# Diffusion-transformer block on eight cores: fewer scores ahead of the self-attention loop, maxima turned a step later, last queries begun inside it, both output products in one bank

## The chip, the cores and the metric

One Trainium2 chip, 8 cores, one program launched on all of them. A core has TensorE (PE, matmul, with its weight loads shown as PEld), VectorE (DVE), ScalarE (ACT), GpSimd (POOL) and SyncE (SP, which issues most DMAs), each with a queue of its own that it works through in order; semaphores tie them together. The metric is the device time in microseconds of the slowest core for one execution. Cores 0 to 3 lie on die 0, cores 4 to 7 on die 1.

## What is computed

Two layers on x of shape (2, 1024, 256), with a context of 64 rows and a condition vector. All arithmetic is float32. Cut to what matters:

```python
def L0(x, ctx, c):            # adaptive LN, 16 heads of 16, 64 context keys
    q = ada_ln(x, c) @ Wq + bq; k, v = split(ada_ln(ctx, c) @ Wkv + bkv)
    return x + softmax(q k^T / 4) v @ Wp + bp
def L1(x, u, t):
    xn = ada_ln(x, t)                       # ln1, aff1
    x = x + mha(xn, xn, xn, sa_*)           # self attention, 1024 keys
    x = x + mha(x, u, u, ca_*)              # cross attention, 64 keys
    xn = ada_ln(x, t)                       # ln2, aff2
    return x + gelu(xn @ ffn_w1 + b1) @ ffn_w2 + b2
out = L1(L0(x, ctx, cond), ctx, cond)
```

## The kernel before

Each core makes 256 rows of the output (`OWN`); four cores share a batch and each of them makes the keys and values of all 1024 tokens itself. Layer 0 and the projections of layer 1 run in two chunks of 512 tokens and fill the first 90 us or so. The change begins after them.

**Ahead of the loop.** Self attention goes over 4 groups of 4 heads (`NG`), with keys in 8 blocks of 128 (`TB`): 32 steps. For the softmax every row's maximum is needed first. A *unit* is one score matmul (`sa_scores`, L717: 128 queries of a head pair against 512 keys) and one maximum over its 512 columns on VectorE (`sa_maximum`, L1180). There are 64 units, 16 to a group. `EARLY` of them (24: units 0 to 23) are made ahead of the loop; units 24 and up are made inside it, two a step (`step_units`), until step 19. The tail of the units ahead of the loop (L814 to L824) has, behind each score, a matmul of `w_joint` = sa_ow x ca_qw (L818) or a clock-keeping matmul whose result nobody reads (`keep_clock`, L589). ScalarE copies `w_joint` out of its bank (L1423). VectorE adds the bias to the context values (`context_values(1)`, L1096) behind the maximum of unit 23, and the loop waits for that add, because it reads bank 4, into which the loop's first weights go.

**Score jobs.** Scores, turned maxima, turned rows and turned outputs pass through three PSUM banks (`J_BANKS`) in the order of a list `JOBS`, written out by hand: job j may start when job j-3 is taken (`next_job`, `sa_job_taken`). A step of the loop (L834) does, on TensorE: two weights matmuls (`sa_weights`, L731, with the maxima as an extra row, into `T_BANKS` 4 to 7), the step's scores, in odd steps the P x V products of the two steps `LAG` = 2 and 3 back (`sa_attend`, L741, 16 instructions), then what the step has besides: in steps 4, 12 and 20 (`TURN_MAX`) the transpose of the next group's maxima (L724), in step 21 the transpose of the core's own rows of x (`sa_turn_rows`, L759), in steps 15, 23 and 31 the transpose of a group's output (L750), in step 25 the transpose of the first half of the outputs (`attn`, L854), in step 29 one product of `project_attention` (L775). ScalarE makes the exponentials (L1445) and copies the outputs (L1430). VectorE joins the two halves of the maxima (L1186, step `TURN_MAX` - 1), copies the turned ones to `maxT_g` (L1193) and SP sends them by DMA as a row into `qm` (L336), for which the first weights of the group wait.

**DMA queue of SP.** Ahead of the loop SP issues, for each group g, the stacked keys of group g+2 for both chunks (`stack`, six DMAs), then the maximum row of group g.

**Behind the loop.** TensorE: the last P x V, the query product of rows 0 to 127 that reads x1 (`query_rows(0)`, L765), the transpose of the last output, `query_rows(1)`, two transposes of `attn` (L882), the eight products with `w_joint` (four need only the first half of `aT`), a `project_attention` product, four scores of three matmuls (L897), four more `project_attention` instructions, two transposes of the maxima (L914) with the first weights (L907), then the picks (L943, which add the maxima) and the other weights, with the sums of the first half (`sum_own(0)`, L922) after the third pair. Then `attend_own`, `sum_own(1)`, `attend_own(1)`, four clock-keeping matmuls, and the output product of each half of the rows (`project_own`, L874). VectorE: query low parts (L1242), maxima (L1249), two adds of the self attention's output onto x (L1255), reciprocals and products in three parts (L1259, L1262), then for each half the sum (L1267) and the layer norm's statistics; GpSimd takes the root. The feed-forward layer (L971, L981) ends the kernel. GpSimd meanwhile splits `ffn_w2` (L452 once the last score is there, L455 after the last P x V) and adds the biases to x (`add_rows`, L364).

Of the kernel before, what the change touches and what calls it, by code (L numbers as in the profile page):

```python
# [6 lines left out]
ALU = mybir.AluOpType  # L7
# [32 lines left out]
TURN_MAX, TURN_OUT = 4, 7  # L40
EARLY_TURN = 25
ROWS_TURN = 21
# [26 lines left out]
def build(nc, t, out):  # L69
    with ExitStack() as ctx:  # L70
# [68 lines left out]
        x2T, xh2 = w_kv0[:, 0, :].rearrange("p (d n) -> p d n", d=DB), w_kv0[:, 1, :].rearrange("p (i n) -> p i n", i=OB)  # L139
        w_joint = w_kv0[:, 0, :].rearrange("p (k n) -> p k n", k=DB)  # L140
# [20 lines left out]
        def bank(c, k):  # L161
# [36 lines left out]
        aT_full, aT_ready, so_full, own_biased, x2_ready = (  # L198
            sem("aT_full"), sem("aT_ready"), sem("so_full"), sem("own_biased"), sem("x2_ready"))
# [57 lines left out]
        def job_bank(job):  # L257
            return ps[:, J_BANKS[JOB[job] % len(J_BANKS)], :]
# [3 lines left out]
        SO_BANKS = tuple(J_BANKS[JOB["out", g] % len(J_BANKS)] for g in (1, NG - 1))  # L262
        FREE_BANKS = (J_BANKS[JOB["out", 2] % len(J_BANKS)], PV_BANK)

        def query_bank(i, o):
            return T_BANKS[2 * i + o]
# [8 lines left out]
        def _(sp):  # L275
# [69 lines left out]
        def _(pool):  # L345
# [119 lines left out]
        def _(pe):  # L465
# [297 lines left out]
            def query_part(i, o, w, rows, d, first=False, last=False):  # L763

                return nc.tensor.matmul(ps[:, query_bank(i, o), 0:P], w[:, d, o * P:(o + 1) * P],  # L765
                                        rows[:, d, i * P:(i + 1) * P], start=first, stop=last)

            def query_rows(i):
                for o in range(DB):
                    for d in range(DB):  # L770
                        query_part(i, o, w_ca[:, 0], x1T, d, first=(d == 0))

            def project_attention(d, i):

# [768 lines left out]
```

## Time and profile before

| | us |
|---|---|
| median of 3 runs | 187.79 |
| lowest, highest | 186.72, 189.1 |
| profiled execution, device time | 187.88 |
| its span on the slowest core (7) | 186.1 |
| spans of the other cores | 183.2 to 185.4 |

A timeline row reads: start, duration, engine, line, operation, output<-inputs, shapes, count; in brackets the engine's idle time just before and what ended it. The start is in us from the first instruction. A matmul's duration includes its modelled end, so a run of n matmuls is better read from start to start. A float32 matmul of this kernel appears as two instructions unless its operands are of the rounded type. PEld idle before a load shows a wait of TensorE as well.

### The profile page before, as it was taken

The page shows a single profiled execution, that of the slowest core. Times are in us where ns is not written, and L with a number is a line of the kernel's source. Part 1 is how long each engine was busy: PE and PEld are TensorE (multiplying, and loading weights), DVE is VectorE, ACT ScalarE, POOL GpSimd, SP SyncE. Part 2 cuts the span into 40 slices and gives each one's busy share as a digit, 9 for nine tenths or more (in the row PEclk, how much of TensorE's full clock was granted, in tenths as well). Part 3 has the DMA queues.
Part 4 walks back from the last instruction along what each step waited for, and adds up shares of the span by engine and source line. Part 5 has one row for each costly group of instructions (what it writes and reads, how often), then busy time and mean ns, then how long its engine had stood idle before and what let it go on. Part 6 is the DMA issues. An engine that isn't in the chain of part 4 may idle for free.

```text
span 186.1 us, 3117 instructions; the slowest of 8 cores (183.2 to 186.1 us)
## 1 busy us (share of the span) xinstructions
PE 173.9 (93%) x1195; PEld 117.9 (63%) x1195; DVE 110.9 (60%) x258; ACT 85.3 (46%) x177; POOL 41.5 (22%) x53
## 2 busy tenths in 40 slices
PE   6689979999899999999987999999899999999994
PEld 2244557667586685657865555655455598757993
DVE  2733997354343847757987978778720119294690
ACT  4003595613444335423303666765779731441730
POOL 1320578400000202006683310000400080205000
PEclk9999999999999999999999999999999999999999
DMA  4899767599000000588976336000000000000001
GB/s 100 264 289 340 264 151 163 188 291 224 7 0 4 0 2 0 137 208 196 210 169 157 100 129 224 2 6 0 0 4 0 2 5 0 0 0 4 0 0 56
DMA packets 7455, 18.12 MB, mean 97 GB/s; under 512 B 1456, under 2 KB 2064, under 8 KB 6928
## 3 DMA queue, kind: packets, MB, share of 16 engines
q1 hardware_dynamic: 7072, 15.76, 31.6%
q0 software_dynamic: 288, 2.10, 3.3%
q8 instruction: 9, 0.15, 0.4%
q10 hardware_dynamic: 80, 0.07, 0.1%
q14 instruction: 6, 0.05, 0.1%
HBM read 9.75 MB, written 0.26 MB: 54 GB/s over the span
## 4 chain that ended last, share of the span: by engine, by line
PE 80%; DVE 10%; DMA 4%; issue 2%; ACT 1%; SPq 0%; DVEq 0%
PE ps L741 8%; PE ps L731 8%; PE ps L717 8%; PE ps L504 6%; PE ps L516 6%; DMA w_ada<-in_w_ada 4%; PE ps L971 4%; PE ps L572 4%; PE ps L581 4%; DVE negmax_half L1180 4%; PE ps L981 3%; PE ps L498 2%; PE ps L562 2%; PE ps L545 2%; PE ps L765 2%
## 5 line engine op out<-in xcount | busy, mean ns | idle before, releaser
L1180 DVE TENSOR_REDUCE negmax_half<-ps 128x1 f32<-128x512 f32 x64 | 40.3, 682 | 11.0 <-PE ps L717 10.7
L1445 ACT ACTIVATE probs<-ps 128x512 f32<-128x512 f32 x64 | 33.3, 605 | 14.0 <-PE ps L731 13.8
L717 PE MATMUL ps<-ka,qm 96*128 96x512 f32 x64 | 25.1, 450 | 0.6 <-issue 0.4
L731 PE MATMUL ps<-qm,ka 97*128 97x512 f32 x64 | 21.2, 424 | 1.0 <-issue 1.0
L741 PE MATMUL ps<-probs,w_ada 128*32 128x256 f32 x256 | 17.1, 385 | 0.0
L717 PEld LDWEIGHTS ps<-ka,qm 96*128 96x128 f32 x64 | 12.0, 188 | 7.5 <-DVE negmax_half L1180 4.6
L350 POOL TENSOR_TENSOR rstd<-spread,minus_half 128x4 f32<-128x4 f32 (+1 forms) x6 | 5.2, 867 | 48.4 <-DVE spread L1024 39.2
L731 PEld LDWEIGHTS ps<-qm,ka 97*128 97x128 f32 x64 | 10.7, 189 | 6.9 <-issue 4.7
L1328 ACT ACTIVATE probs<-ps 128x512 f32<-128x512 f32 x16 | 8.5, 598 | 13.2 <-PE ps L537 13.2
L1042 DVE TENSOR_REDUCE negmax<-ps 128x16 f32<-128x1024 f32 x8 | 9.7, 1223 | 6.4 <-PE ps L516 6.1
L516 PE MATMUL ps<-kbd,qkT 128*128 128x512 f32 x48 | 12.1, 397 | 1.4 <-DVE qkT L1034 1.4
L516 PEld LDWEIGHTS ps<-kbd,qkT 128*128 128x128 f32 x48 | 8.7, 188 | 4.4 <-issue 2.7
L1318 ACT ACTIVATE qkT<-ps,small 128x512 fp32r<-128x512 f32 x8 | 5.5, 685 | 12.7 <-PE ps L504 12.7
L741 PEld LDWEIGHTS ps<-probs,w_ada 128*32 128x32 f32 x256 | 6.7, 109 | 7.2 <-ACT probs L1445 2.6
L364 POOL TENSOR_TENSOR x_tok<-x_tok,bc 128x512 f32<-128x512 f32 (+1 forms) x5 | 8.5, 1709 | 4.8 <-DVE x_tok L1255 4.2
L596 PE MATMUL ps<-xT 128*128 128x512 f32 x8 | 7.8, 1101 | 1.4 <-DVE xT L1100 1.4
L1312 ACT ACTIVATE xT<-ps,ada_b,ada_a 128x512 f32<-128x512 f32 x8 | 5.9, 773 | 5.7 <-PE ps L498 5.6
L1199 DVE RECIPROCAL rec_g<-ps 128x8 f32<-128x8 f32 x4 | 0.8, 207 | 12.3 <-PE ps L750 12.3
L581 PE MATMUL ps<-w_sa,xT 128*128 128x256 f32 x32 | 8.2, 382 | 0.0
L455 POOL TENSOR_TENSOR ka<-xh,qkT 128x2048 fp32r<-128x2048 f32 x1 | 4.5, 4517 | 15.4 <-PE ps L741 15.4
L425 POOL TENSOR_TENSOR w_ada<-w_ada,bc 128x256 f32<-128x256 f32 x8 | 5.7, 731 | 10.1 <-ACT w_ada L1339 10.1
L971 PE MATMUL ps<-w_kv,xT 128*128 128x128 f32 x64 | 7.6, 277 | 0.0
(173 smaller groups left out, 313.1 us busy)
## 6 DMA issues: line engine op xcount, KB each, us to landing
ka<-qkT SPq DMA_DIRECT2D x48, 128.0 KB, 2.4
w_ada<-in_w_ada SPq DMA_DIRECT2D x4, 512.0 KB, 8.5
qm<-probs SPq DMA_DIRECT2D x12, 128.0 KB, 2.3
x_tok<-in_x SPq DMA_DIRECT2D x2, 512.0 KB, 8.7
w_sa<-in_w_sa SPq DMA_DIRECT2D x1, 1024.0 KB, 14.7
w_ca<-in_w_ca SPq DMA_DIRECT2D x1, 1024.0 KB, 8.7
xT<-in_w POOLq DMA_DIRECT2D x1, 1024.0 KB, 6.2
xh<-in_w POOLq DMA_DIRECT2D x1, 1024.0 KB, 6.2
```

Source lines behind the costliest of these rows:

```text
L364: nc.gpsimd.tensor_tensor(rows, rows, bc[:, BROAD.index(name)].unsqueeze(1).to_broadcast([P, n, D]), ALU.add).then_inc(done, 1)
L504: last = nc.tensor.matmul(bank(c, 2 + o), w[:, d, o * P:(o + 1) * P], xT[:, d, c * CH:(c + 1) * CH], start=(d == 0), stop=(d == DB - 1))
L516: last = nc.tensor.matmul(bank(c, i % 2 * 2 + d), qkT[:, l, d, at:at + P], kbd[:, 0, r, d, :], start=(k == 0), stop=(k == len(PRODUCTS) - 1))
L581: last = nc.tensor.matmul(ps[:, SA_VALUE_BANKS[c][i // 2], i % 2 * D:(i % 2 + 1) * D], xT[:, d, at:at + P], w_sa[:, 2, d, :], start=(d == ...
L717: nc.tensor.matmul(job_bank(("scores", u)), qm[0:MAX_ROW, g, hp, s, i * P:(i + 1) * P], ka[0:MAX_ROW, 2 * g + s, h * CH:(h + 1) * CH], sta ...
L731: nc.tensor.matmul(ps[:, T_BANKS[u % len(T_BANKS)], :].rearrange("p (e n) -> p e n", e=2), ka[0:MAX_ROW + 1, 2 * g + s, kb * P:(kb + 1) * ...
L741: last = nc.tensor.matmul(ps[32 * j:32 * j + 32, PV_BANK, 0:OWN], v_grp[:, kb, g * HG + j, :], sa_probs[:, step % 4, j, :], start=(kb == 0 ...
L971: last = nc.tensor.matmul(ps[:, 2 * i + f // 4, f % 4 * P:(f % 4 + 1) * P], w_1[:, d, f * P:(f + 1) * P], x2T[:, d, i * P:(i + 1) * P], st ...
L1042: nc.vector.tensor_reduce(negmax[:, c, i, :], ps[:, k:k + 2, :].rearrange("p d (h k) -> p (d h) k", k=LK), AX.X, ALU.max, negate=True).the ...
L1180: nc.vector.tensor_reduce(negmax_half[:, h, g, n:n + 1], job_bank(("scores", u)), AX.X, ALU.max, negate=True).then_inc(sa_job_taken, 1)
L1328: nc.scalar.activation(probs[:, p, :], ps[:, WEIGHT_BANKS[c][p], :], ACT.Exp, scale=SCALE).then_inc(exp_done[c], 1)
L1445: nc.scalar.activation(to, ps[:, T_BANKS[u % len(T_BANKS)], :], ACT.Exp, scale=SCALE).then_inc(sa_exp_done, 1)
```

## The change

- `EARLY` goes from `FIRST + 8` to `FIRST + 6`: units 22 and 23 are made in the loop. Steps 2 and 3 (`CAUGHT_UP`) make three units each, so that from step 4 on the units stand where they stood. Two `keep_clock` matmuls fall away with them, since each of the two scores had one.
- VectorE's `context_values(1)` stands ahead of the maxima of units 17 and up.
- The maxima are joined in kb 3 as before (`JOIN_MAX`) and turned in kb 5 (was 4), on TensorE ahead of the step's P x V. The rows are turned in step 22 (was 21).
- SP sends the maximum row of group g between the two chunks of the stacked keys of group g+2, not behind both.
- `project_attention` is gone, with the two adds on VectorE (L1255) and their semaphores. The queries of rows 0 to 127 are begun in steps 28 and 30, in banks of their own (`query_early`: two products with x1, one with the first half of `aT`), and those of rows 128 to 255 around the last output's transpose; that transpose goes to T bank 4.
- The sums of cross attention are made after all weights; reciprocals and products go by halves of the rows (each product covers both banks of 128 columns), into `own_recips` and `own_out` in the space of `w_ada`. The self attention's output product (w_sa) and the cross attention's (w_ca) are summed in one bank for each half (`OWN_OUT_BANKS`), and VectorE adds the sum to x once.
- GpSimd adds the bias ca_ob once the rows have been turned, ahead of the second part of splitting `ffn_w2`.

```diff
-TURN_MAX, TURN_OUT = 4, 7
+JOIN_MAX, TURN_MAX, TURN_OUT = 3, 5, 7
-ROWS_TURN = 21
+ROWS_TURN = 22
+QUERY_STEPS = (28, 30)
...
-        EARLY = FIRST + 8
+        EARLY = FIRST + 6
+        CAUGHT_UP = (2, 3)
         def step_units(t):
-            return [u for u in (EARLY + 2 * t, EARLY + 2 * t + 1) if u < ALL_UNITS]
+            first = EARLY + 2 * t + sum(t > k for k in CAUGHT_UP)
+            return [u for u in range(first, first + 2 + (t in CAUGHT_UP)) if u < ALL_UNITS]
...
+            if job == ("out", NG - 1):
+                return ps[:, T_BANKS[0], :]
...
+        QUERY_BANKS = ((TURNED_BANK, J_BANKS[JOB["rows", 0] % len(J_BANKS)]), T_BANKS[2:4])
-        OWN_PV_BANKS, OWN_SUM_BANKS = (2, 0), (3, 1)
+        OWN_PV_BANKS, OWN_SUM_BANKS, OWN_OUT_BANKS = (0, 1), (2, 3), T_BANKS[2:4]
...
-                    for c in range(NC):
-                        stack(c, range(g + 2, g + 3), k_high, k_low)
+                    stack(0, range(g + 2, g + 3), k_high, k_low)
                 sp.wait_ge(sa_job_taken, JOB["maxima", g] + 1)
                 sp.dma_start(to, maxT_g[0:UNITS, g % 2, :].bitcast(F32)).then_inc(sa_max_in[g % 2], 16)
+                if g + 2 < NG:
+                    stack(1, range(g + 2, g + 3), k_high, k_low)
...
+            pool.wait_ge(sa_job_full, JOB["rows", 0] + 1)
+            add_rows("L1_xcond_ca_ob", 0, OB, own_biased)
             pool.wait_ge(ffn_split, 1)
             pool.wait_ge(sa_pv_done, NG * TB)
             nc.gpsimd.tensor_tensor(w_2_parts[1], w_2, w_2_parts[0].bitcast(F32), ALU.subtract).then_inc(ffn_split, 1)
-            pool.wait_ge(x2_ready, OB)
-            add_rows("L1_xcond_ca_ob", 0, OB, own_biased)
...
+            def query_early(i, o):
+                for d in range(DB):
+                    query_part(i, o, w_ca[:, 0], x1T, d, first=(d == 0))
+                query_part(i, o, w_joint, aT, 0)
...
+                    if kb == TURN_MAX and g + 1 < NG:
+                        sa_turn_maxima(g + 1)
                     if step > LAG and step % ATTENDED == ATTENDED - 1:
                         for earlier in range(step - LAG - 1, step - LAG - 1 + ATTENDED):
                             sa_attend(earlier)
-                    if kb == TURN_MAX and g + 1 < NG:
-                        sa_turn_maxima(g + 1)
...
-                    if step == EARLY_TURN + 4:
+                    if step in QUERY_STEPS:
                         pe.wait_ge(aT_ready, 1)
-                        project_attention(0, 0)
+                        pe.wait_ge(sa_job_taken, JOB["rows", 0] + 1)
+                        query_early(0, QUERY_STEPS.index(step))
...
-            query_rows(0)
+            query_part(1, 0, w_ca[:, 0], x1T, 0, first=True)
+            query_part(1, 0, w_ca[:, 0], x1T, 1)
             sa_turn_out(NG - 1)
-            query_rows(1)
+            query_part(1, 0, w_joint, aT, 0)
+            query_early(1, 1)
...
-            for i in range(OB):
-                for o in range(DB):
-                    query_part(i, o, w_joint, aT, 0)
...
-            project_attention(1, 0).then_inc(so_full, 1)
...
-            for d in range(DB):
-                last = project_attention(d, 1)
-            last.then_inc(so_full, 1)
...
-                if u == 2:
-                    sum_own(0)
+            sum_own(0)
             attend_own(0)
             sum_own(1)
             attend_own(1)
-            keep_clock(4, 7)
-            for i in range(OB):
-                pe.wait_ge(cout_ready, i + 2)
-                project_own(w_ca[:, 3], aT, i, 4 + i, co_full)
+            for i in range(OB):
+                project_own(w_sa[:, 3], aT, i, first=True)
+            for i in range(OB):
+                pe.wait_ge(cout_ready, i + 1)
+                project_own(w_ca[:, 3], own_out, i, last=True).then_inc(co_full, 1)
...
+            context_values(1)
             for u in range(FIRST + 1, EARLY):
                 sa_maximum(u)
-            context_values(1)
...
-            dve.wait_ge(own_biased, 1)
-            for i in range(OB):
-                dve.wait_ge(so_full, i + 1)
-                nc.vector.tensor_tensor(x_tok[:, i], ps[:, SO_BANKS[i], 0:D], x_tok[:, i], ALU.add).then_inc(x2_ready, 1)
-            for n, (d, first, last) in enumerate(((0, 0, OB), (1, 0, 1), (1, 1, 2))):
...
+            for d in range(DB):
                 dve.wait_ge(csum_full, d + 1)
+                nc.vector.reciprocal(own_recips[:, d, 0:P], ps[:, OWN_SUM_BANKS[d], 0:P]).then_inc(crec_done, 1)
+            for i in range(OB):
+                own = slice(i * P, (i + 1) * P)
+                if i > 0:
+                    for d in range(DB):
+                        nc.vector.reciprocal(own_recips[:, d, own], ps[:, OWN_SUM_BANKS[d], own]).then_inc(crec_done, 1)
+                dve.wait_ge(crec_done, DB * (i + 1))
+                dve.wait_ge(cpv_full, DB)
+                nc.vector.tensor_tensor(own_out[:, :, own], ps[:, OWN_PV_BANKS[0]:OWN_PV_BANKS[1] + 1, own],
+                                        own_recips[:, :, own], ALU.mult).then_inc(cout_ready, 1)
```

## Rows read from the trace of the kernel before

**Rows 1.** The page, part 1: busy time and share of each engine.
```profile
PE 173.9 (93%) x1195; PEld 117.9 (63%) x1195; DVE 110.9 (60%) x258; ACT 85.3 (46%) x177; POOL 41.5 (22%) x53
```
**Rows 2.** Timeline around the loop's start, start and duration in us first.
```profile
94.30 1.03 PE L491 MATMUL ps<-w_ca,ctxT 128*128 128x256 f32 x4
...
95.31 0.78 SPq L336 DMA_DIRECT2D qm<-maxT_g  x1
...
95.59 4.56 DVE L1180 TENSOR_REDUCE negmax_half<-ps 128x1 f32<-128x512 f32 x7 [0.76 <-PE ps L717]
...
98.03 0.60 ACT L1423 ACTIVATE w_kv<-ps 128x512 f32<-128x512 f32 x1 [5.54 <-PE ps L818]
...
100.06 0.41 DVE L1096 TENSOR_TENSOR vtx<-ps,bc 128x256 f32<-128x256 f32 x1
100.58 0.70 PE L731 MATMUL ps<-qm,ka 97*128 97x512 f32 x2 [0.99 <-issue]
...
101.55 4.87 DVE L1180 TENSOR_REDUCE negmax_half<-ps 128x1 f32<-128x512 f32 x8 [1.07 <-PE ps L717]
```
**Rows 3.** Timeline of steps 4 to 8: weights of steps 4, 6 and 8, maximum row.
```profile
106.11 0.73 PE L731 MATMUL ps<-qm,ka 97*128 97x512 f32 x2
...
108.62 13.99 SPq L336 DMA_DIRECT2D qm<-maxT_g  x2
...
109.89 0.73 PE L731 MATMUL ps<-qm,ka 97*128 97x512 f32 x2
...
110.75 0.53 POOL L448 DMA_DIRECT2D xh<-in_w  x1 [6.98 <-DMA qm<-maxT_g]
...
113.07 0.73 PE L731 MATMUL ps<-qm,ka 97*128 97x512 f32 x2
```
**Rows 4.** Timeline of steps 20 and 29.
```profile
132.15 1.89 POOL L452 CAST qkT<-xh 128x2048 fp32r<-128x2048 f32 x1 [20.87 <-PE ps L717]
...
133.27 0.78 DVE L1186 TENSOR_TENSOR negmax_g<-negmax_half 128x8 f32<-128x8 f32 x1
...
134.21 0.27 PE L724 MATMUL ps<-small,negmax_g 128*8 128x128 f32 x1 [0.54 <-DVE negmax_g L1186]
...
145.26 0.70 PE L775 MATMUL ps<-w_sa,w_p 128*128 128x256 f32 x2
```
**Rows 5.** Waits from 132.9 to 149.3: total us, times, longest.
```profile
PEld ps L731 <- ACT probs L1445: 0.7, 2, 0.4
```
**Rows 6.** Grouped lines, same stretch: count, busy us, mean ns, idle before.
```profile
L1445 ACT ACTIVATE probs<-ps 128x512 f32<-128x512 f32 x24 | 12.5, 611 | 3.1 <-PE ps L731 3.1
```
**Rows 7.** Timeline from the last P x V to the first pick.
```profile
149.18 1.16 PE L765 MATMUL ps<-w_kv,w_ca 128*128 128x128 f32 x8
149.32 0.38 ACT L1430 ACTIVATE pv_sb<-ps 128x256 f32<-128x256 f32 x1 [0.96 <-PE ps L741]
...
150.18 0.38 PE L750 MATMUL ps<-small,pv_sb 128*128 128x128 f32 x2
...
151.52 1.95 PE L765 MATMUL ps<-w_p,w_kv 128*128 128x128 f32 x16
...
153.74 2.98 PE L897 MATMUL ps<-kbd,qoT 128*128 128x512 f32 x12
...
156.56 1.02 PE L775 MATMUL ps<-w_sa,w_p 128*128 128x256 f32 x4
...
158.95 0.19 PEld L943 LDWEIGHTS ps<-maxT,pick 128*128 128x128 f32 x1
```
**Rows 8.** Timeline of VectorE, reciprocals and products.
```profile
161.82 1.76 DVE L1259 RECIPROCAL w_q<-ps 128x256 f32<-128x256 f32 x1 [3.71 <-PE ps L922]
...
163.61 0.42 DVE L1262 TENSOR_TENSOR w_p<-ps,w_q 128x256 f32<-128x256 f32 x1
...
165.14 0.94 DVE L1259 RECIPROCAL w_q<-ps 128x128 f32<-128x128 f32 x1
166.12 0.29 DVE L1262 TENSOR_TENSOR w_p<-ps,w_q 128x128 f32<-128x128 f32 x1
```

More of the change, by code:

```diff
@@ L139, in build @@
         x2T, xh2 = w_kv0[:, 0, :].rearrange("p (d n) -> p d n", d=DB), w_kv0[:, 1, :].rearrange("p (i n) -> p i n", i=OB)
+        own_recips, own_out = (w_ada[:, n, 0, :].rearrange("p (d n) -> p d n", d=DB) for n in (0, 1))
         w_joint = w_kv0[:, 0, :].rearrange("p (k n) -> p k n", k=DB)
@@ L763, in query_part @@
             def query_part(i, o, w, rows, d, first=False, last=False):
-                return nc.tensor.matmul(ps[:, query_bank(i, o), 0:P], w[:, d, o * P:(o + 1) * P],
+                return nc.tensor.matmul(ps[:, QUERY_BANKS[i][o], 0:P], w[:, d, o * P:(o + 1) * P],
                                         rows[:, d, i * P:(i + 1) * P], start=first, stop=last)
-            def query_rows(i):
-                for o in range(DB):
-                    for d in range(DB):
-                        query_part(i, o, w_ca[:, 0], x1T, d, first=(d == 0))
-            def project_attention(d, i):
-                return nc.tensor.matmul(ps[:, SO_BANKS[i], 0:D], aT[:, d, i * P:(i + 1) * P], w_sa[:, 3, d, :],
-                                        start=(d == 0), stop=(d == DB - 1))
+            def query_early(i, o):
+                for d in range(DB):
+                    query_part(i, o, w_ca[:, 0], x1T, d, first=(d == 0))
+                query_part(i, o, w_joint, aT, 0)
             pe.wait_ge(x1_ready[1], 2)
@@ L853, in _ @@
                         for i in range(OB):
-                            last = nc.tensor.transpose(ps[:, SO_BANKS[0], i * P:(i + 1) * P], attn[:, i, 0:P], ident)
+                            last = nc.tensor.transpose(ps[:, TURNED_BANK, i * P:(i + 1) * P], attn[:, i, 0:P], ident)
                         last.then_inc(aT_full, 1)
-                    if step == EARLY_TURN + 4:
+                    if step in QUERY_STEPS:
                         pe.wait_ge(aT_ready, 1)
-                        project_attention(0, 0)
+                        pe.wait_ge(sa_job_taken, JOB["rows", 0] + 1)
+                        query_early(0, QUERY_STEPS.index(step))
             for step in range(NG * TB - LAG, NG * TB):
                 sa_attend(step)
-            pe.wait_ge(sa_job_taken, JOB["rows", 0] + 1)
             pe.wait_ge(sa_exp_done, 2 * NG * TB)
-            query_rows(0)
+            query_part(1, 0, w_ca[:, 0], x1T, 0, first=True)
+            query_part(1, 0, w_ca[:, 0], x1T, 1)
             sa_turn_out(NG - 1)
@@ L870, in turn_own, with project_own @@
                 last.then_inc(done, 1)
-            def project_own(w, src, i, k, done):
+            def project_own(w, src, i, first=False, last=False):
                 for d in range(DB):
-                    last = nc.tensor.matmul(ps[:, k, 0:D], src[:, d, i * P:(i + 1) * P], w[:, d, :],
-                                            start=(d == 0), stop=(d == DB - 1))
-                last.then_inc(done, 1)
-            query_rows(1)
+                    done = nc.tensor.matmul(ps[:, OWN_OUT_BANKS[i], 0:D], src[:, d, i * P:(i + 1) * P], w[:, d, :],
+                                            start=(first and d == 0), stop=(last and d == DB - 1))
+                return done
+            query_part(1, 0, w_joint, aT, 0)
+            query_early(1, 1)
             pe.wait_ge(sa_job_taken, len(JOBS))
@@ L1227, in _ @@
                         sa_maximum(u)
-                    if kb == TURN_MAX - 1 and g + 1 < NG:
+                    if kb == JOIN_MAX and g + 1 < NG:
                         sa_join_maxima(g + 1)
@@ L1251, in _ @@
                                             AX.X, ALU.max, negate=True).then_inc(cmax_done, 1)
-            dve.wait_ge(own_biased, 1)
+            for d in range(DB):
+                dve.wait_ge(csum_full, d + 1)
+                nc.vector.reciprocal(own_recips[:, d, 0:P], ps[:, OWN_SUM_BANKS[d], 0:P]).then_inc(crec_done, 1)
             for i in range(OB):
-                dve.wait_ge(so_full, i + 1)
-                nc.vector.tensor_tensor(x_tok[:, i], ps[:, SO_BANKS[i], 0:D], x_tok[:, i], ALU.add).then_inc(x2_ready, 1)
-            for n, (d, first, last) in enumerate(((0, 0, OB), (1, 0, 1), (1, 1, 2))):
-                own = slice(first * P, last * P)
-                dve.wait_ge(csum_full, d + 1)
-                nc.vector.reciprocal(attn[:, d, own], ps[:, OWN_SUM_BANKS[d], own]).then_inc(crec_done, 1)
-                dve.wait_ge(crec_done, n + 1)
-                dve.wait_ge(cpv_full, d + 1)
-                nc.vector.tensor_tensor(aT[:, d, own], ps[:, OWN_PV_BANKS[d], own], attn[:, d, own],
-                                        ALU.mult).then_inc(cout_ready, 1)
+                own = slice(i * P, (i + 1) * P)
[6 more added lines that the diff above has]
+                                        own_recips[:, :, own], ALU.mult).then_inc(cout_ready, 1)
             dve.wait_ge(own_biased, 2)
@@ L1266, in own_sum @@
                 dve.wait_ge(co_full, i + 1)
-                nc.vector.tensor_tensor(x_tok[:, i], ps[:, 4 + i, 0:D], x_tok[:, i], ALU.add).then_inc(ln2_step[i], 1)
+                nc.vector.tensor_tensor(x_tok[:, i], ps[:, OWN_OUT_BANKS[i], 0:D], x_tok[:, i], ALU.add).then_inc(ln2_step[i], 1)
             def own_stats(i):
```

20 lines of the change are left out of this document (7 added, 13 removed).

## The prediction

> **What bounds the kernel now.** I read the page's busy shares first, then the timeline, stage by stage, from the last scores ahead of the self-attention loop to the feed-forward layer, and the waits and the grouped lines for the loop's last third. TensorE is busy 93% of the span [rows 1], so time goes only where its instructions go, or where it stands still for another engine. VectorE is busy 60% of the span, so it isn't the bound of the whole, but it is in one stretch.
>
> Three places matter. **(a) The start of the loop.** The loop's first weights matmul starts at 100.58, 0.11 us after VectorE's `vtx` add has ended (100.06 + 0.41), and that add was queued behind seven maxima that end at 100.15 [rows 2]. The maxima of the first steps then run without a gap: eight in 4.87 us from 101.55, 0.61 each, and a score can't start until the bank used three jobs before it is taken. **(b) The turns of the maxima in steps 4, 12 and 20.** Two steps take 3.18 us from weights to weights (109.89 to 113.07), but the two with the turn take 3.78 (106.11 to 109.89) [rows 3]: the turned bank takes a place in the ring of three score banks, with only two scores behind the maxima. **(c) The stretch behind the loop**, a strict chain: from the first query product at 149.18 to the first pick matmul at 158.95 [rows 7], then the reciprocals [rows 8]. Nothing there lies beside other steps; what is taken off is earned.
>
> **Part 1: two scores fewer ahead of the loop, `vtx` add moved forward.** TensorE loses two scores and two clock-keeping matmuls (0.23 us each). The add now stands before the maxima: L491 ends at 95.33 and VectorE was idle for 0.76 us before 95.59 [rows 2], so it runs from 95.4 to 95.8, mostly in idle time; the maxima, 0.61 each once behind, are level again by the fifth. The loop then waits for the joint copy on ScalarE (ends 98.63), one clock-keeping matmul follows, and the weights can start near 99.13: 1.45 us earlier. The maximum row's DMA is issued at 95.31; one of the same kind lands 2.13 us after its issue (108.62 to 110.75 [rows 3]), so by 97.5, and is no bound. Its place ahead of the second half of the stack DMAs moves three DMA issues behind it; the keys that these carry are first read in step 8 (group 2) and step 16 (group 3), over 10 us later. No cost.
>
> But the two scores aren't gone, they are in steps 2 and 3. VectorE must make ten maxima in the loop instead of eight: first one at 99.13 + 0.97 (the distance of before, 100.58 to 101.55) = 100.10, then 10 x 0.605 gives 106.15 where before it was 101.55 + 4.87 = 106.42. So of 1.45 us about **0.25** stays. Bounds: 0 (VectorE never level) to 1.2 (if maxima weren't the bound).
>
> **Part 2: turn of the maxima a step later.** In step 5 the turn lies behind four scores; it waits for the maximum of the second of them only. From VectorE's distances that is some 2.2 us after the weights of step 4 begin, where the products P x V start anyway at 2.18; the transpose itself costs 0.12, the wait 0.1. So 3.4 in place of 3.78, **0.35** for group 2. In group 1 VectorE comes in with the backlog of part 1 and I take **0.25**. Bounds for each: 0 and 0.6 (3.78 - 3.18).
>
> In group 3 (step 20) there are no scores left. TensorE turned the maxima at 134.21 after 0.54 us idle, because the join took 0.78 us, to 134.05 [rows 4]; it ended together with GpSimd's cast (132.15 + 1.89 = 134.04). Now the step-21 weights (0.47) stand ahead of the turn, so the P x V products start 0.5 sooner. The Trainium skill, "SBUF — State Buffer", section "SBUF: two separate sides", has a rule for this: GpSimd and a VectorE instruction with two SBUF inputs exclude each other for a whole instruction. By that rule the join ends at the cast's end again, and the trace agrees: the two ends lie 0.01 us apart. Without the rule the turn would follow at 133.9 and the sum would be 185.3.
>
> **Part 3: queries begun in steps 28 and 30.** Added to the loop: 2 x 3 products of two instructions each; eight such take 1.16 us [rows 7], 0.14 each, so 0.75 per step with the change of operands, 1.5 in all. Removed: L775 in step 29, 0.7 us [rows 4]. So +0.8 of TensorE work. Half is covered: before, the weights of this third stood waiting for ScalarE's exponentials, 0.7 us in two places of about 0.4 [rows 5], and I count one of them as cover. ScalarE has 24 exponentials, 12.5 us, and idles 3.1 before them for weights [rows 6], so it is near but not the bound. Net +0.4, against the 0.5 from group 3: **0.1** gained up to the end of the last P x V. Bounds: loss of 0.8 (no cover), gain of 0.5 (all covered). `add_rows` on GpSimd moves to step 22, 1.3 us beside nothing that needs it. The queued subtraction behind it waits for the loop's end anyway.
>
> **Part 4: behind the loop.** Take 149.18 as T. The transposes of the last outputs came at T+1.00 behind eight query instructions; now four (0.58), and ScalarE's copy `pv_sb` ends at T+0.52 [rows 7], so T+0.62: 0.38 gained. Of the 16 product instructions from 151.52 the eight that need no last half are now done ahead of the output's second transposes; the other eight wait for ScalarE's copy instead (0.65 after those transposes where it was 1.13): 0.48. The score products thus start at T+3.7 (before 153.74 = T+4.56). The two instructions L775 between lay in a wait already. Behind the scores the four L775 from 156.56 held the next transpose back 0.86; without them VectorE's fourth maximum is the bound (0.73 behind the last scores), which returns 0.12: 0.74. Together **1.6** at the first pick (158.95).
>
> **Part 5: sums later, output products in one bank.** `sum_own(0)` moves behind the last picks: the first reciprocal, at 161.82 = 2.87 after the first pick, comes at about 3.2. VectorE then has four reciprocals of 128 columns at 0.94 and two products of 256 at 0.42: 4.6 us. Before: 1.76 + 2 x 0.94 and 0.42 + 2 x 0.29: 4.6 too, from 161.82 to 166.41 [rows 8]. Rows 0 to 127 are done earlier, but `own_sum(0)` stands behind the second product in VectorE's queue in both kernels, so only the end counts: **0.3 lost**. The eight instructions of the w_sa product (four L775 took 0.86, so 1.7 us) take the place of four clock-keeping matmuls and run on TensorE under the reciprocals, and the first w_ca product ends near 7.2 after the first pick; VectorE is free at 7.8. Hidden; if the reciprocals were no cover it would cost 1.7. The two adds L1255 leave VectorE before the reciprocals, where it was idle: nothing. The feed-forward layer is unchanged.
>
> **Sum.** 0.25 + 0.25 + 0.35 + 0.1 + 1.6 - 0.3 = 2.25. The profiled run took 187.88 with a span of 186.1; the median of the runs is 187.79, as good as the same. 187.8 - 2.2 = **185.6**.
>
> **Rivals.**
> - *Early start kept in full*: maxima don't hold the loop, 1.45 instead of 0.25: 184.4. Against it: eight maxima without a gap in steps 0 to 3 [rows 2]. For it: only 0.61 per maximum and two scores of 0.23. Chance 0.12.
> - *Query products paid in full*: 1.5 in steps 28 and 30 on the path and the cover gone: loss of 0.8 in place of a gain of 0.1, 186.5. For it: TensorE at 93%. Against: the two stalls of 0.4 [rows 5]. Chance 0.15.
> - *The maximum row lands too late, slower than before*. The turn is a step later, so the DMA is too: before it landed 2.3 us ahead of step 8 (110.75 against 113.07 [rows 3]), now some 0.8, then 1.2 and 1.5 for groups 2 and 3. A landing of L us costs 3 x (L - 2.13) - 3.5; it eats the 2.2 from L = 4.0 on. At 5 us: 5.1 lost, 190.7. Against it: the DMA stands ahead of the stack's, not behind. Chance 0.05.
> - *The turn still holds the ring* (part 2 gives nothing): 186.2. Chance 0.1.
>
> The forecast itself has 0.58, with 184.8 to 186.4. A measurement of this kernel tells about 2% from no change (runs from 186.72 to 189.1). Faster by over 2% means under 184.0: the first rival with a little more, and the upper bounds of part 2: 0.14. Slower by over 2%, above 191.5, only the late row: 0.03, and I keep 0.04. Within: 0.82. The range takes in the first two rivals with their spread: 184.0 to 187.2.
>
> **What would show it.** In the profile after: first L731 product near 99.1 and the maximum of unit 31 ending near 106.1; no turn between steps 4 and 5; two-step periods of 3.4 with a turn; no wait of the weights of steps 8, 16 and 24 for a DMA; last P x V about 0.95 earlier; 8.1 us from the first query product to the first pick where there were 9.8; reciprocals of 0.94 x4 and `own_sum(0)` about 7.9 after the first pick. It is wrong if TensorE waits for `aT` in step 28 (its copy would end near 142.5), if the first pick distance stays above 9, or if the w_ca product of the first rows comes after 7.8.

## The result and the profile after

| | before | changed |
|---|---|---|
| median, us (17 runs each) | 188.18 | 186.05 |
| ratio, 95% interval | | 0.9899 [0.9874, 0.9924] |
| profiled execution, us | 187.88 | 185.42 |
| its span on the slowest core | 186.1 | 183.6 |

The kernel is 1.0% faster, 1.9 us of 188.2 (1.4 to 2.4 by the interval). The medians count all 17 runs; the ratio leaves out the executions that fell in a slower state, with a lower granted clock on some cores. The forecast was 185.6, 2.2 us less than before.

```profile
span 183.6 us, 3102 instructions; the slowest of 8 cores (181.4 to 183.6 us)
...
PE 171.4 (93%) x1189; PEld 117.1 (64%) x1189; DVE 110.0 (60%) x256; ACT 85.2 (46%) x177; POOL 41.3 (22%) x53
```

TensorE's share is the same as in [rows 1], since its busy time fell by 2.5 us and so did the span: the shares say nothing of where the time went.

The profiled cores start the stage in question at different times, so all that follows is told as a distance from one landmark, **M**: the start of VectorE's copy of group 0's turned maxima. Up to M the two kernels do the same. On the cores of before M lies between 91.7 and 94.6, and the slowest core is one where it is late; 0.8 of the 2.5 us of span lies ahead of M and isn't due to the change. In the kernel before (core 7):

```profile
94.57 0.27 DVE L1193 CAST maxT_g<-ps 8x128 fp32r<-8x128 f32 x1
```

In the timeline of the changed kernel (core 3), from M to the first steps of the loop:

```profile
93.76 0.27 DVE L1185 CAST maxT_g<-ps 8x128 fp32r<-8x128 f32 x1
...
94.62 0.42 DVE L1088 TENSOR_TENSOR vtx<-ps,bc 128x256 f32<-128x256 f32 x1 [0.60 <-PE ps L494]
...
94.96 3.18 DVE L1172 TENSOR_REDUCE negmax_half<-ps 128x1 f32<-128x512 f32 x5
...
97.87 0.50 PE L592 MATMUL ps<-ka,pick 96*128 96x512 f32 x1 [0.22 <-ACT w_kv L1415]
98.21 0.68 PE L734 MATMUL ps<-qm,ka 97*128 97x512 f32 x2
...
99.17 6.07 DVE L1172 TENSOR_REDUCE negmax_half<-ps 128x1 f32<-128x512 f32 x10 [1.02 <-PE ps L720]
```

The add ran in what was idle time, the loop starts at M+4.45 (before: 100.58 - 94.57 = 6.01), and yet VectorE stands idle for 1.02 us ahead of its first maximum in the loop, as it did in [rows 2] (1.07). Ten maxima then run without a gap and end at M+11.48, against M+11.85.

The turn of group 1, steps 4 to 8:

```profile
104.93 0.73 PE L734 MATMUL ps<-qm,ka 97*128 97x512 f32 x2
...
107.28 0.27 PE L727 MATMUL ps<-small,negmax_g 128*8 128x128 f32 x1
...
108.48 0.73 PE L734 MATMUL ps<-qm,ka 97*128 97x512 f32 x2
...
108.63 0.70 SPq L337 DMA_DIRECT2D qm<-maxT_g  x1
...
110.77 0.53 POOL L451 DMA_DIRECT2D xh<-in_w  x1 [11.40 <-DMA qm<-maxT_g]
...
111.67 0.73 PE L734 MATMUL ps<-qm,ka 97*128 97x512 f32 x2
```

Two steps with a turn take 3.55 (104.93 to 108.48) where [rows 3] had 3.78. Against the 3.18 of two steps without a turn that is 0.37, 0.12 for the transpose and 0.25 for its wait. The maximum row still lands 2.14 after its issue, and 0.9 us ahead of the weights of step 8. Group 3's turn and the steps with the queries:

```profile
130.53 1.89 POOL L455 CAST qkT<-xh 128x2048 fp32r<-128x2048 f32 x1 [19.23 <-PE ps L720]
...
131.65 0.79 DVE L1178 TENSOR_TENSOR negmax_g<-negmax_half 128x8 f32<-128x8 f32 x1
...
132.59 0.27 PE L727 MATMUL ps<-small,negmax_g 128*8 128x128 f32 x1
...
140.97 0.73 PE L734 MATMUL ps<-qm,ka 97*128 97x512 f32 x2
...
141.54 0.61 PE L768 MATMUL ps<-w_kv,w_ca 128*128 128x128 f32 x4
...
142.77 1.07 PE L744 MATMUL ps<-probs,w_ada 128*32 128x256 f32 x16
```

The join is as long as in [rows 4] and ends with GpSimd's cast again (132.44 and 132.42). Steps 28 and 29 take 1.80 from weights to P x V (140.97 to 142.77). The two steps before them, which have four weights matmuls and no queries, take 1.11 (138.86 to 139.97), so the six query instructions are 0.69.

Behind the loop:

```profile
147.93 0.71 PE L768 MATMUL ps<-w_kv,w_ca 128*128 128x128 f32 x4
...
148.60 0.41 PE L753 MATMUL ps<-small,pv_sb 128*128 128x128 f32 x2
...
150.40 1.16 PE L768 MATMUL ps<-w_p,w_kv 128*128 128x128 f32 x8 [0.26 <-ACT w_p L1446]
...
151.82 3.00 PE L894 MATMUL ps<-kbd,qoT 128*128 128x512 f32 x12 [0.27 <-DVE qoT L1234]
...
156.32 0.19 PEld L935 LDWEIGHTS ps<-maxT,pick 128*128 128x128 f32 x1
...
159.62 1.82 DVE L1246 RECIPROCAL w_ada<-ps 128x128 f32<-128x128 f32 x2 [4.07 <-PE ps L915]
...
161.82 1.76 DVE L1251 RECIPROCAL w_ada<-ps 128x128 f32<-128x128 f32 x2
...
163.62 0.42 DVE L1254 TENSOR_TENSOR w_ada<-ps,w_ada 128x256 f32<-128x256 f32 x1
163.96 0.41 DVE L1259 TENSOR_TENSOR x_tok<-ps,x_tok 128x256 f32<-128x256 f32 x1
```

From the first query product to the first pick it is 8.39 us where [rows 7] gave 9.77. The first reciprocal comes 3.30 after the pick, where [rows 8] gave 2.87. In these rows the pick is its weight load, as in [rows 7]; from here on "the pick" is its matmul, which starts 0.11 us later, so 3.30 becomes 3.19 and 2.87 becomes 2.76.

These distances repeat closely: over the eight cores of a profiled execution, and over two executions, each lies within 0.05 us of its mean. Means of the eight cores (a join is VectorE's joining of the two halves of the maxima, `own_sum(0)` its add of the summed products of rows 0 to 127 onto x):

| us | before | changed |
|---|---|---|
| first weights of the loop | M+6.01 | M+4.45 |
| join of group 1 (all maxima of steps 0 to 3 done) | M+11.89 | M+11.51 |
| join of group 2 | M+25.20 | M+24.61 |
| join of group 3 | M+38.69 | M+37.87 |
| last P x V ends | M+54.68 | M+54.22 |
| from there to the first score product | 4.49 | 3.82 |
| from there to the first pick | 9.81 | 8.43 |
| first pick to own_sum(0) | 7.46 | 7.53 |
| first pick to the first feed-forward product (L971, now L963) | 10.99 | 11.17 |

Differences down the table: 0.38 at the start, 0.21 and 0.23 at the turns of groups 1 and 2, then 0.36 **lost** between the join of group 3 and the last P x V, 1.38 gained behind it, 0.18 lost after the pick. In all 1.66 us, within the interval of the ratio. Of the 0.18, 0.07 lies ahead of `own_sum(0)` and 0.11 between it and the feed-forward layer; why the latter grew no run shows.

The 0.36 can be followed further by where P x V starts (means of the eight cores). In steps 26 and 27 it starts at M+47.40 before and at M+46.19 in the changed kernel, 1.21 sooner, so the turn of group 3 (with the turn of the rows) gained 0.39 on top of the join's 0.82. The queries and what they replaced then lost 0.75.

### The profile page after: what moved, and what is told of

It reads as the page before. It is cut to its first block, busy times and chain, and to the rows that moved or that the text cites. A ratio compares the mean times of both kernels' runs of the same rounds, so it can differ in the third digit from the quotient of the medians.

```text
span 183.6 us, 3102 instructions; the slowest of 8 cores (181.4 to 183.6 us)
## 1 busy us (share of the span) xinstructions
PE 171.4 (93%) x1189; PEld 117.1 (64%) x1189; DVE 110.0 (60%) x256; ACT 85.2 (46%) x177; POOL 41.3 (22%) x53
## 4 chain that ended last, share of the span: by engine, by line
PE 80%; DVE 11%; DMA 4%; issue 2%; ACT 1%; SPq 0%; DVEq 0%
PE ps L744 9%; PE ps L734 8%; PE ps L720 7%; PE ps L507 7%; PE ps L519 6%; DVE negmax_half L1172 5%; PE ps L963 4%; PE ps L575 4%; DMA w_ada<-in_w_ada 4%; PE ps L584 4%; PE ps L973 3%; PE ps L501 2%; PE ps L565 2%; PE ps L548 2%; PE ps L768 2%; PE ps L536 2%
## 5 line engine op out<-in xcount | busy, mean ns | idle before, releaser
L599 PE MATMUL ps<-xT 128*128 128x512 f32 x8 | 6.8, 977 | 1.4 <-DVE xT L1092 1.4
L963 PE MATMUL ps<-w_kv,xT 128*128 128x128 f32 x64 | 7.6, 277 | 0.0
L575 PE MATMUL ps<-w_p,outT 128*128 128x256 f32 x32 | 7.6, 385 | 0.0
```

The lines of the kernel that those rows point to most:

```text
L575: last = nc.tensor.matmul(bank(c, 2 + i // 2)[:, i % 2 * D:(i % 2 + 1) * D], outT[:, d, at:at + P], w_p0[:, d, :], start=(d == 0), stop=(d ...
L963: last = nc.tensor.matmul(ps[:, 2 * i + f // 4, f % 4 * P:(f % 4 + 1) * P], w_1[:, d, f * P:(f + 1) * P], x2T[:, d, i * P:(i + 1) * P], st ...
```

## The experiments

Each was timed beside the kernel before on its chip; "the changed kernel" is the first of them. Distances are means of the eight cores unless said otherwise.

**The changed kernel, repeated.** No edit.

> The changed kernel unaltered, the yardstick for the others on this chip. Distances are taken from the end of nothing but one landmark, the start of VectorE's copy of group 0's turned maxima (M): first weights of the loop M+4.45, unit 31's maximum ends M+11.48, weights of step 20 at M+37.56, first query product behind the loop M+54.17, first pick 8.39 after it. Ratio to the kernel before 0.990.

Ratio 0.9915 [0.9881, 0.9949], 186.67 us; M+4.45, join of group 1 at M+11.51, last P x V at M+54.23, pick 8.42: the yardstick holds.

**All 24 units ahead of the loop again.**

```diff
-        EARLY = FIRST + 6
-        CAUGHT_UP = (2, 3)
+        EARLY = FIRST + 8
+        CAUGHT_UP = ()
```

> The changed kernel with all 24 units ahead of the loop again (no step of three units), the bias add on VectorE still ahead of the maxima. Theory (maxima are the bound through step 3, and the two units moved into the loop put 1.0 us of idle time into VectorE's row of maxima at the loop's start): the loop starts 0.45 later, at M+4.9, yet unit 31's maximum ends near M+10.8, 0.7 us EARLIER than in the changed kernel, and the time is 0.5 to 0.7 us lower. Rival (what counts is when TensorE enters the loop): unit 31 at M+11.9 and 0.4 us slower than the changed kernel.

Ratio 0.9851 [0.9800, 0.9901], 185.85 us, 0.8 less than the changed kernel. First weights at M+4.87, later by 0.42, but the join of group 1 at M+10.67, earlier by 0.84; the last P x V at M+53.37, earlier by 0.86. Core 1's timeline, with M at 95.15:

```profile
96.35 4.38 DVE L1172 TENSOR_REDUCE negmax_half<-ps 128x1 f32<-128x512 f32 x7
...
100.02 0.63 PE L734 MATMUL ps<-qm,ka 97*128 97x512 f32 x2
...
100.92 4.87 DVE L1172 TENSOR_REDUCE negmax_half<-ps 128x1 f32<-128x512 f32 x8 [0.19 <-PE ps L720]
```

The idle time before the first maximum in the loop is 0.19 in place of 1.02. The two scores ahead of the loop were what VectorE had to do while TensorE made the first weights. Moving them into the loop starts the loop sooner and ends its first steps later: that edit, the first in the change's name, costs 0.84 us by distance. By time the two intervals, 0.9800 to 0.9901 and 0.9881 to 0.9949, overlap a little.

**The add ahead of the maxima, alone, in the kernel before.**

```diff
+            context_values(1)
             for u in range(FIRST + 1, EARLY):
                 sa_maximum(u)
-            context_values(1)
```

> The kernel before with one part of the change alone: VectorE's bias add of the context values ahead of the maxima of units 17 and up instead of behind unit 23. Theory: this add was the whole of the wait at the loop's start; first weights at M+4.9 instead of M+6.01, unit 31 at M+10.8 instead of M+11.85, about 1.0 us off the kernel's time (ratio 0.994 to 0.995). Rival (the loop's start waits for something else, the joint copy or the maximum row's DMA, with the add only ending last by chance): less than 0.3 us.

Ratio 0.9935 [0.9904, 0.9966]. First weights at M+4.87, join of group 1 at M+10.68 (before: 11.89), last P x V at M+53.49 (before: 54.68). One moved instruction of 0.41 us takes off 1.2. In [rows 2] VectorE spends 1.40 us between its early maxima and the first in the loop (100.15 to 101.55), 0.32 of it in the rest of the add and 1.07 idle; here only idle time is left, 0.18 (core 1):

```profile
100.51 4.87 DVE L1180 TENSOR_REDUCE negmax_half<-ps 128x1 f32<-128x512 f32 x8 [0.18 <-PE ps L717]
```

So part 1 of the change is a gain of 1.2 and a loss of 0.84.

**Maxima turned in steps 4, 12 and 20 again.**

```diff
-JOIN_MAX, TURN_MAX, TURN_OUT = 3, 5, 7
+JOIN_MAX, TURN_MAX, TURN_OUT = 3, 4, 7
```

> The changed kernel with the maxima turned in steps 4, 12 and 20 again (still ahead of any P x V). Theory (a turn with two scores behind the maxima holds the ring of three banks; in group 3 the weights of step 21 no longer hide the join): two-step periods with a turn back from 3.55 to 3.78 in groups 1 and 2, the first P x V after step 20 0.45 later relative to the step's weights; in all 0.9 us slower than the changed kernel. Rival (order of turn and P x V is what mattered, or the turn is worth nothing): within 0.2 us of it.

Ratio 0.9953 [0.9926, 0.9980], 187.59 us, 0.9 more than the changed kernel. (It ran on another chip, on which the kernel before took 188.38 against 188.37.) Join of group 2 at M+24.85 (+0.24), of group 3 at M+38.33 (+0.46), last P x V at M+55.17 (+0.94). The first two turns are worth 0.23 each, the third 0.48.

**Maxima turned another step later.**

```diff
-JOIN_MAX, TURN_MAX, TURN_OUT = 3, 5, 7
+JOIN_MAX, TURN_MAX, TURN_OUT = 3, 6, 7
```

> The changed kernel with the turn one step later still, in steps 6, 14 and 22. In the changed kernel the maximum row lands 2.14 us after its issue and 0.9 us ahead of the weights of step 8. Theory (the DMA row has its point of decision there): the row is issued about 2 us later, the weights of steps 8 and 16 wait for it 1.0 to 1.5 us each, those of step 24 less; 2 to 4 us slower than the changed kernel. Rival (landing faster or weights covered by other work of TensorE): under 0.7 us slower.

189.25 us, ratio 1.0011 [0.9977, 1.0046]: the whole gain is gone. On seven cores the last P x V ends at M+56.0 to M+56.3, 1.9 later than in the changed kernel. TensorE idles there for 0.85 to 1.19 us until the row lands for step 8, and for 0.2 or less in step 16, where the theory had 1.0 to 1.5 for each. On core 7, in this execution of 192.99 us, the last P x V ends at M+60.4:

```profile
112.09 0.70 SPq L337 DMA_DIRECT2D qm<-maxT_g  x1
...
115.74 0.50 PEld L734 LDWEIGHTS ps<-qm,ka 97*128 97x128 f32 x2 [2.80 <-DMA qm<-maxT_g]
```

The row landed 3.65 us after its issue there (2.2 to 2.5 on the others); why, no run shows. Busy time by stretches of that core (TensorE, its weight loads, VectorE, ScalarE, GpSimd, granted clock, DMA share, GB/s) shows what followed:

```profile
112.00:115.70 3.70, 1.42 (x17) 0.53 (x17) 1.25 (x3) 0.30 (x1) 0.00 (x0) 0.97 0.38 92
115.70:119.20 3.50, 3.46 (x8) 2.51 (x8) 1.35 (x3) 1.95 (x4) 0.53 (x1) 0.50 0.58 180
```

After the wait of 2.8 us, in a stretch in which TensorE had been busy for 1.42 of 3.70 us, its granted clock was 0.50, the 1.2 GHz level, and about 3 us more went there (its last P x V is over 4 us behind the other cores', of which 1.1 to 1.5 is the longer wait: 2.80 against 1.3 to 1.7 of idle weight loads). The slower rival of the forecast, a row that lands too late, is real one step further on, at a smaller price than it named.

**GpSimd's cast held until group 3's maxima are turned.**

```diff
-            pool.wait_ge(sa_job_full, JOB["scores", ALL_UNITS - 1] + 1)
+            pool.wait_ge(sa_job_full, JOB["maxima", NG - 1] + 1)
             nc.gpsimd.tensor_copy(w_2_parts[0], w_2).then_inc(ffn_split, 1)
```

> The changed kernel with GpSimd's cast of ffn_w2 held until group 3's maxima have been turned (it then runs from about step 21 on). Theory (the join of group 3 took 0.79 us only because GpSimd and a VectorE instruction with two SBUF inputs exclude each other): the join takes 0.2 or less, the turn follows the four weights without a wait, 0.2 to 0.3 us sooner. Rival (the join is long for a reason of its own, its wait for the last maximum): still 0.7 to 0.8, nothing gained.

Ratio 0.9900 [0.9866, 0.9935], not to be told from the yardstick by time. By distance: join 0.17 long instead of 0.79, turn 0.23 sooner, last P x V at M+54.00 (0.23 sooner), on all eight cores. Core 5:

```profile
133.05 0.17 DVE L1178 TENSOR_TENSOR negmax_g<-negmax_half 128x8 f32<-128x8 f32 x1
...
134.16 1.89 POOL L455 CAST qkT<-xh 128x2048 fp32r<-128x2048 f32 x1 [21.45 <-PE ps L727]
```

The join has two SBUF inputs, and it was long only while GpSimd's cast ran. This is what the rule of the Trainium skill ("SBUF — State Buffer", section "SBUF: two separate sides") says, and here it has a price of 0.23 us.

**sum_own(0) back behind the third pair of picks.**

```diff
                 last.then_inc(cst_full, 1)
-            sum_own(0)
+                if u == 2:
+                    sum_own(0)
```

> The changed kernel with sum_own(0) back behind the third pair of picks. Theory (one chain of reciprocals on VectorE, whose second member waits for the second sum): the first reciprocal starts 0.4 sooner, but the last exponentials come about 0.6 later and with them the second sum; own_sum(0) 0.3 to 0.8 later than the changed kernel's 7.64 after the first pick. Rival (only the first reciprocal's start counts): 0.3 sooner.

Ratio 0.9952 [0.9920, 0.9984]. First reciprocal 2.76 after the pick (changed: 3.19), own_sum(0) 8.34 after it (7.53), so 0.81 lost, as much as at the first feed-forward product (11.98 against 11.17). Core 1, with the pick at 156.95:

```profile
159.70 0.96 DVE L1247 RECIPROCAL w_ada<-ps 128x128 f32<-128x128 f32 x1 [3.63 <-PE ps L915]
...
161.82 0.96 DVE L1247 RECIPROCAL w_ada<-ps 128x128 f32<-128x128 f32 x1 [1.16 <-PE ps L915]
```

The second reciprocal waits 1.16 us for the second sum. With reciprocals by halves of the rows, the late sum is needed for the first half already; the later place of the first sum is what makes that order good.

**The self attention's output product left out.**

```diff
             for i in range(OB):
-                project_own(w_sa[:, 3], aT, i, first=True)
+                pass
             for i in range(OB):
                 pe.wait_ge(cout_ready, i + 1)
-                project_own(w_ca[:, 3], own_out, i, last=True).then_inc(co_full, 1)
+                project_own(w_ca[:, 3], own_out, i, first=True, last=True).then_inc(co_full, 1)
```

> The changed kernel without the self attention's output product (the eight instructions of w_sa before the w_ca ones are left out, so x lacks that term). Theory (they lie under the reciprocals, VectorE's second product sets the end): own_sum(0) stays 7.64 after the first pick within 0.1, time unchanged within 0.2 us. Rival (TensorE is the bound there): 1.0 us or more off.

Ratio 0.9953 [0.9921, 0.9985] against 0.9915 [0.9881, 0.9949]: eight instructions fewer and by the ratios 0.7 us **more** than the changed kernel, which neither theory had. The intervals overlap, so the kernel was run again with a new pair of theories.

> The changed kernel without the self attention's output product, once more, since the profile of the first look was of no use and its time was, if anything, longer than the changed kernel's (ratio 0.9953 to the kernel before, against 0.9915). Theory A (the product is hidden and nothing else): own_sum(0) 7.5 after the first pick, ratio 0.990 to 0.992. Theory B (the product hides nothing but keeps TensorE busy; without it some cores show a lower granted clock for a stretch behind it, and the feed-forward layer there takes 1 to 2 us longer on those cores): same distances up to own_sum(0) on every core, a granted clock under 1.00 in the last 20 us of one or more cores, ratio 0.994 to 0.997.

Ratio 0.9961 [0.9928, 0.9994], 0.9 us more than the yardstick's 0.9915. The product is hidden: on all eight cores own_sum(0) comes 7.53 after the pick, just as with it. But the first feed-forward product comes 11.17 after the pick on five cores, and 13.80, 12.66 and 12.64 on cores 3, 5 and 7. Core 3 by stretches (columns as above), and TensorE's output products there:

```profile
160.00:165.00 5.00, 3.88 (x44) 2.29 (x42) 3.44 (x5) 3.01 (x5) 0.00 (x0) 1.00 0.00 0
165.00:170.00 5.00, 4.01 (x9) 3.17 (x10) 3.41 (x11) 0.00 (x0) 0.91 (x2) 0.57 0.00 0
```

```profile
163.86 1.13 PE L874 MATMUL ps<-w_ca,w_ada 128*128 128x256 f32 x4 [1.11 <-DVE w_ada L1254]
165.99 2.08 PE L874 MATMUL ps<-w_ca,w_ada 128*128 128x256 f32 x4 [1.00 <-DVE w_ada L1254]
```

TensorE idled 1.11 and 1.00 us in close succession, then its granted clock was 0.57 on average (between its levels of 1.2 and 2.4 GHz), and these four instructions took 2.08 instead of 1.13. The other cores have the same two idle times; cores 5 and 7 lost their clock behind them too, the other five did not. So such gaps can cost the clock and need not, and what decides it is not shown. All this is one execution, at 189.99 us the longest of its twelve. The timed runs behind the ratios bear it out: a core's mean granted clock was 0.975 or less in 9 of 136 records without the product and in none of 216 with it.

**Clock-keeping matmuls in its place.**

```diff
-            for i in range(OB):
-                project_own(w_sa[:, 3], aT, i, first=True)
+            keep_clock(8, OWN_OUT_BANKS[1])
...
-                project_own(w_ca[:, 3], own_out, i, last=True).then_inc(co_full, 1)
+                project_own(w_ca[:, 3], own_out, i, first=True, last=True).then_inc(co_full, 1)
```

> As before this one, the self attention's output product is left out (so x lacks it), but eight clock-keeping matmuls stand in its place, about as long (8 x 0.22 = 1.8 us). Theory B: no lower granted clock in the tail, ratio back at that of the changed kernel, 0.990 to 0.992. Theory A: no difference between this and the one without the filler.

Ratio 0.9903 [0.9873, 0.9932], 186.51 us, like the changed kernel, and the granted clock reads 1.00 on all eight cores from 155 to 175. Core 3:

```profile
160.00:165.00 5.00, 5.00 (x47) 3.17 (x45) 4.04 (x6) 2.38 (x4) 0.00 (x0) 1.00 0.00 0
```

TensorE is busy throughout where it had been for 3.88 of 5, and no core's mean granted clock is 0.975 or less in the 80 records behind this ratio. So the product does a second job. The Trainium skill, "TensorE: Matmul & The Clock Gate", section "What's actually happening" in Part 1, has the clock as throttled by default and released by activity; the rows agree.

**Queries of rows 0 to 127 behind the loop.**

```diff
-QUERY_STEPS = (28, 30)
+QUERY_STEPS = ()
...
             sa_turn_out(NG - 1)
+            query_early(0, 0)
+            query_early(0, 1)
```

> The changed kernel with the queries of rows 0 to 127 made behind the loop, after the last output's transpose, none in steps 28 and 30. Theory (0.87 us each on TensorE in the loop, of which 0.36 lay under waits for ScalarE; behind the loop the same 12 instructions of 0.136 delay the second transposes by 1.6): last P x V at about M+52.9 instead of M+54.23, first score product 5.3 to 5.4 behind it instead of 3.82; 0.2 us slower in all, so the place of the queries hardly matters. Rival (the loop's last steps are ScalarE's, queries there are free): last P x V stays, 1.5 us slower.

Ratio 0.9906 [0.9869, 0.9943]. Last P x V at M+53.03 (1.20 sooner), first score product 5.14 behind it (1.32 later), pick 9.74 (1.32 later). In all 0.1 slower by distance; the theory had 0.2. Core 6, the weights and P x V of steps 26 and 27, then 28 and 29 (which still wait for ScalarE), then 30 and 31:

```profile
139.55 1.18 PE L734 MATMUL ps<-qm,ka 97*128 97x512 f32 x4
...
140.66 1.07 PE L744 MATMUL ps<-probs,w_ada 128*32 128x256 f32 x16
...
141.66 1.36 PE L734 MATMUL ps<-qm,ka 97*128 97x512 f32 x4
142.51 0.19 PEld L734 LDWEIGHTS ps<-qm,ka 97*128 97x128 f32 x1 [0.30 <-ACT probs L1441]
...
142.95 1.07 PE L744 MATMUL ps<-probs,w_ada 128*32 128x256 f32 x16
...
143.95 1.19 PE L734 MATMUL ps<-qm,ka 97*128 97x512 f32 x4
...
145.07 1.07 PE L744 MATMUL ps<-probs,w_ada 128*32 128x256 f32 x16
```

From weights to P x V the three pairs take 1.11, 1.29 and 1.12; with queries the last two took 1.80 each. So a query group is 0.69 of TensorE (1.80 - 1.11), and of the 1.38 us of the two groups 1.20 is paid and 0.18 lies in ScalarE's wait.

**Both gains together.** All 24 units ahead of the loop and the cast held back (the edits of the second and the seventh experiment shown above).

> The changed kernel with all 24 units ahead of the loop (as in the second experiment) and GpSimd's cast held until group 3's maxima are turned (as in the seventh). Theory (the two gains lie in different stretches and add): group 1's join at M+10.67, group 3's turn 0.24 sooner, last P x V at M+53.1; 1.1 us off the changed kernel's time, ratio 0.984 to 0.985. Rival (the second gain falls into a wait of ScalarE): M+53.35 and 0.986.

185.69 us, ratio 0.9869 [0.9825, 0.9913]. Join of group 1 at M+10.68, last P x V at M+53.16, 1.07 sooner than the changed kernel: the gains add. By time it can't be told from the 24 units alone (0.9851), by distance it is 0.21 better. It is faster than the kernel before; against the changed kernel that is shown by distance alone, since the intervals of the ratios overlap.

## Why the prediction was right, and where it was off

The direction, the size (2.2 forecast; 1.9 by the ratio, 1.66 by distances) and the range held. One sign that the forecast named did not come: the last P x V is 0.46 earlier, not 0.95. Term by term:

| term | forecast | measured |
|---|---|---|
| part 1, start of the loop | 0.25 | 0.38 |
| part 2, group 1's turn | 0.25 | 0.21 |
| part 2, group 2's turn | 0.35 | 0.23 |
| group 3's turn and queries in the loop | +0.1 | -0.36 |
| behind the loop, to the first pick | 1.6 | 1.38 |
| sums, reciprocals, output products | -0.3 | -0.18 |
| sum | 2.25 | 1.66 |

- **Part 1** held in mechanism: first weights at M+4.45 (forecast 99.13, which is M+4.56), ten maxima at 0.61 as the bound. The forecast put the lost 1.2 us of the early start down to the maxima as the bound. It didn't see that the idle time ahead of those maxima was of the change's own making, and that leaving the units where they were would have been better. The idle time of 1.07 stood in [rows 2]; what was missing was the question what could fill it.
- **Part 2** held for groups 1 and 2, the second a third smaller than forecast: the wait of the turn for its bank is 0.25 and not 0.1. In group 3 the turn earned 0.39 between the two kernels and 0.48 by the run with the turn in step 20 (forecast 0.5), and the join was blocked by the cast as said.
- **Part 3 is the step that failed in size**: "Net +0.4". Measured, it is 0.75: 1.38 of queries, less 0.35 for the removed L775, less 0.28 of waits for ScalarE. In the kernel before (core 7):

```profile
142.97 1.36 PE L731 MATMUL ps<-qm,ka 97*128 97x512 f32 x4
...
144.26 1.07 PE L741 MATMUL ps<-probs,w_ada 128*32 128x256 f32 x16
...
145.61 1.27 PE L731 MATMUL ps<-qm,ka 97*128 97x512 f32 x4
...
146.81 1.07 PE L741 MATMUL ps<-probs,w_ada 128*32 128x256 f32 x16
```

The removed L775 was taken at 0.7, the duration in [rows 4], which includes the modelled end of the matmul; from its start at 145.26 to the next weights at 145.61 it is 0.35. The cover was taken as one stall of 0.4 from the idle times of the weight loads in [rows 5]; but from weights to P x V steps 28 and 29 take 1.29 and steps 30 and 31 1.20, against 1.11 without a wait, so the waits held 0.18 and 0.10. The query group itself was taken at 0.75 and is 0.69 (six instructions at the 0.14 of that text would be 0.84).
- **Part 4** was 0.2 too high: the score products start 3.89 after the first query product (forecast 3.7), 0.08 of it ahead of the two transposes of `attn` and 0.09 from the start of the last query products to the scores, where TensorE now waits for VectorE's low part (0.27) with no L775 between. From the scores to the pick 0.71 was gained (forecast 0.74). No run takes this part back alone; it is read from the two traces.
- **Part 5** held: counted from the pick's weight load, as the forecast did, the first reciprocal comes at 3.3 (forecast 3.2) and `own_sum(0)` at 7.64 where 7.9 was forecast; between them lie 4.3 us where the kernel before had 4.7. "The feed-forward layer is unchanged" leaves out the 0.11 that grew between `own_sum(0)` and its first product. "Hidden" is shown for the product, by leaving it out. Only the sentence on what it replaced, four clock-keeping matmuls, was too light: that work is needed there.
- **The misses partly cancel.** Parts 2, 3 and 4 earned 0.84 less than forecast, and parts 1 and 5 came out 0.25 better; so far as the total stayed near, this is luck.
- **Rivals.** The early start wasn't kept in full. "Query products paid in full" came closer than the forecast: it had 0.8 lost on the path, measured 0.75. Its time of 186.5 left out the 0.5 of group 3's turn; with it the stretch comes to -0.3, measured -0.36. The turn did give something. The late maximum row didn't happen; the slack of 0.9 us at step 8 (forecast 0.8) is gone one step later, at a price of 2.6 us by the medians.

## What to carry to other kernels

Starting a loop earlier is worth nothing by itself: look at the engine that bounds its first steps, and ask what it does while the others warm up. One small instruction in a strict queue can cost three times its length, if another engine waits for it and it then waits for that engine. Where a filler keeps TensorE's clock, useful work can take its place, but taking both away costs more than it saves. The price of a matmul is read from start to start: the printed duration of L775 was twice what its place in the queue took (0.70 and 0.35). And a transfer that is moved one step later needs its remaining slack worked out, since the next step may cost more than all steps before gained.

## What the runs showed that was not expected

- Leaving out eight hidden TensorE instructions made the kernel slower by 0.7 and 0.9 us (0.9953 and 0.9961 against 0.9915), and clock-keeping matmuls in their place brought it back (0.9903).
- A wait of 2.8 us in the middle of the loop was followed by some 6 us at half the granted clock on the core that had it (0.50 from 115.7 to 119.2 and again from 119.2 to 122.0), though TensorE was busy for 3.46 of the first 3.50 us and for all of the rest.
- The same distance between two instructions repeats within 0.05 us on eight cores and between executions of the changed kernel (within 0.1 in the other kernels, but for the one with the turn in step 6), where the total time of one kernel spreads by over 1 us. Edits worth 0.2 us can be told by distances, not by times.
